# Gate and up weights turned tile by tile during the MLP, kept in DRAM, and loaded plainly in its last block

## The edit

It adds a DRAM buffer wguT. Each rounded gate or up tile (128 rows) is turned on its own by a transposing DMA from wgoA into one of two small SBUF buffers (KVN, and the first third of QSC), and stored from there to wguT in pieces of 128 columns. Eight tiles are turned in the down phase of the first block, 14 ahead of the ninth W2 load of the second block, eight in its down phase, and 14 ahead of the ninth W2 load of the third. In the last block's up phase wguT is loaded by plain DMAs: chunks 4 and 5 into the columns of G1 that held the first three blocks' inputs, chunks 0 to 3 into W1's columns as TensorE finishes with them. The matmuls of the feed-forward read the weights from their new places, and the turned down weights also go to other places, in four transposing DMAs in place of two.

```diff
@@ -97,6 +97,7 @@
     dscr("w2scr", [MLP, D])
     dscr("wgoA", [44 * 128, D])
     dscr("wgoB", [8 * 128, FI])
+    dscr("wguT", [12 * 128, 4096])
     dscr("x2scr", [T, D])
 
     with contextlib.ExitStack() as ctx:
@@ -163,6 +164,8 @@
         a_tr = [sig(f"a_block_transposed{i}", 16) for i in range(QC)]
         xr_ld = [sig(f"x_block_reloaded{i}", 16) for i in range(QC)]
         ft_ld = [sig(f"ffn_chunk_transposed{i}", 16) for i in range(6)]
+        tile_tr = [sig(f"weight_tile_transposed{i}", 16) for i in range(2)]
+        tile_st = [sig(f"transposed_tile_stored{i}", 16) for i in range(2)]
         fd_ld = sig("ffn_down_transposed", 16)
         xq_tr = [sig(f"ffn_input_transposed{i}", 16) for i in range(2)]
         hq_tr = sig("ffn_hidden_transposed", 16)
@@ -259,13 +262,25 @@
         CHUNKS = [(c, 512 if c < 5 else 256) for c in range(6)]
         THIRDS = [(0, 1024), (1, 1024), (2, 768)]
 
-        def gate_up(c, up):
-            base, w = (32768 + c * 8192, 512) if c < 4 else ((0, 512) if c == 4 else (8192, 256))
-            return BIG[:, base + up * 8 * w:base + (up + 1) * 8 * w].rearrange("p (f n) -> p f n", n=w)
-
-        def down(k2):
-            b = 12288 + k2 * 1024 if k2 < 20 else 65536 + (k2 - 20) * 1024
-            return BIG[:, b:b + 1024]
+        def gate_up(c, up, ft):
+
+            if c < 4:
+                return blk(G4 if ft < 4 else GV, ft % 4, MLP, c * 1024 + up * 512, c * 1024 + up * 512 + 512)
+            at, w = (up * 512, 512) if c == 4 else (1024 + up * 256, 256)
+            return blk(G1, ft, T, at, at + w)
+
+        def down(k2, half):
+            if k2 < 16:
+                return blk(G3, k2, 1024, half * 512, half * 512 + 512)
+            if k2 < 18:
+                return BIG[:, 65536 + (k2 - 16) * 1024 + half * 512:65536 + (k2 - 16) * 1024 + half * 512 + 512]
+            return blk(G1, 2 * (k2 - 18) + half, T, 1536, 2048)
+
+        def scratch(c, up):
+            w = CHUNKS[c][1]
+            return dram["wguT"][(2 * c + up) * 128:(2 * c + up + 1) * 128, 0:8 * w].rearrange("p (f n) -> p f n", n=w)
+
+        TURN = [KVN[:, :], QSC[:, 0:1024]]
 
         XQT = [KVN[:, :], BIG[:, 67584:68608]]
         HT = BIG[:, 69632:72448]
@@ -431,18 +446,18 @@
                     e.wait_ge(ft_ld[c].at("ffn"))
                     e.wait_ge(ac.at("ffn", "silu", i - 2) if i >= 2 else dv.at("mlp", "sum", 12 + (0, 1, 3)[i]))
                     chain([PS[b][:, 0:w]], [XQT[tt % 2][:, ft * 128:ft * 128 + 128] for ft in range(FT)],
-                          [[gate_up(c, 0)[:, ft, :]] for ft in range(FT)]).then_inc(*mm.inc("ffn", "g", i))
+                          [[gate_up(c, 0, ft)] for ft in range(FT)]).then_inc(*mm.inc("ffn", "g", i))
                     if i >= 2:
                         e.wait_ge(dv.at("ffn", "h", i - 2))
                     chain([PS[b + 1][:, 0:w]], [XQT[tt % 2][:, ft * 128:ft * 128 + 128] for ft in range(FT)],
-                          [[gate_up(c, 1)[:, ft, :]] for ft in range(FT)]).then_inc(*mm.inc("ffn", "u", i))
+                          [[gate_up(c, 1, ft)] for ft in range(FT)]).then_inc(*mm.inc("ffn", "u", i))
 
             def downs(tt):
                 e.wait_ge(hq_tr.at("ffn", tt))
                 e.wait_ge(fd_ld.at("ffn"))
                 e.wait_ge(dv.at("ffn", "sum", tt - 1) if tt else dv.at("mlp", "sum", 14))
                 chain([PS[4][:, :], PS[5][:, :]], [HT[:, k2 * 128:k2 * 128 + 128] for k2 in range(22)],
-                      [[down(k2)[:, 0:512], down(k2)[:, 512:1024]] for k2 in range(22)]).then_inc(*mm.inc("ffn", "d", tt))
+                      [[down(k2, 0), down(k2, 1)] for k2 in range(22)]).then_inc(*mm.inc("ffn", "d", tt))
             gates(0)
             for tt in range(1, TT):
                 gates(tt)
@@ -987,6 +1002,7 @@
                 weight_tiles(tiles[3:])
                 if tc == QC - 1:
                     e.wait_ge(pl.at("result", 67))
+                    e.wait_ge(tile_st[1].at(43))
                     quant_input(0)
                 for j in range(4):
                     tt = tc * 4 + j
@@ -1277,10 +1293,37 @@
                 e.wait_ge(dv.at("na", "ln", tt))
                 turned(G1, tt, blk(G2, tt, D), a_tr[tt // 4], "all")
 
+            def turn_tile(k):
+                e.wait_ge(qw_st[k % 2].at(k))
+                if k >= 2:
+                    e.wait_ge(tile_st[k % 2].at(k - 2))
+                elif k == 0:
+                    e.wait_ge(mm.at("num", TT - 1))
+                h.dma_start_transpose(out=TURN[k % 2].rearrange("p (f n) -> p f n", n=128),
+                                      in_=dram["wgoA"][k * 128:(k + 1) * 128, :]).then_inc(*tile_tr[k % 2].inc(k))
+
+            def keep_tile(k):
+                e.wait_ge(tile_tr[k % 2].at(k))
+                up, c, j = k // 22, k % 22 // 4, k % 22 % 4
+                h.dma_start(out=scratch(c, up)[:, :, j * 128:j * 128 + 128], in_=TURN[k % 2].rearrange("p (f n) -> p f n", n=128)
+                            ).then_inc(*tile_st[k % 2].inc(k))
+
+            def turn_tiles(k0, k1):
+                for k in range(k0, k1):
+                    turn_tile(k)
+                    if k:
+                        keep_tile(k - 1)
+
             def chunk(c, up):
-                w = CHUNKS[c][1]
-                r0 = up * FI + c * 512
-                h.dma_start_transpose(out=gate_up(c, up), in_=dram["wgoA"][r0:r0 + w, :]).then_inc(*ft_ld[c].inc("ffn"))
+                if c < 4:
+                    at = c * 1024 + up * 512
+                    for i, buf in enumerate((G4, GV[:, 0:16384])):
+                        h.dma_start(out=buf.rearrange("p (f n) -> p f n", n=MLP)[:, :, at:at + 512],
+                                    in_=scratch(c, up)[:, 4 * i:4 * i + 4, :]).then_inc(*ft_ld[c].inc("ffn"))
+                else:
+                    at, w = (up * 512, 512) if c == 4 else (1024 + up * 256, 256)
+                    h.dma_start(out=G1.rearrange("p (f n) -> p f n", n=T)[:, :, at:at + w], in_=scratch(c, up)
+                                ).then_inc(*ft_ld[c].inc("ffn"))
 
             def input_tile(tt):
                 e.wait_ge(dv.at("ffn", "xq", tt))
@@ -1288,25 +1331,45 @@
                     e.wait_ge(mm.at("ffn", "u", (tt - 2) * 6 + 5))
                 h.dma_start_transpose(out=XQT[tt % 2].rearrange("p (f n) -> p f n", n=128), in_=rot(0)
                                       ).then_inc(*xq_tr[tt % 2].inc("ffn", tt))
-            for tc in range(QC):
-                for k2 in range(0 if tc else 8, 32):
+            for k2 in range(8, 32):
+                w2_in(0, k2)
+                if k2 % 3 == 1:
+                    turn_tiles(k2 // 3 - 3, k2 // 3 - 2)
+            for tc in range(1, QC):
+                for k2 in range(8):
                     w2_in(tc, k2)
-
-                    if tc == QC - 1 and k2 >= 8 and k2 % 2:
-                        if k2 == 9:
-                            e.wait_ge(mm.at("mlp", "up", 127))
-                            for k in (42, 43):
-                                e.wait_ge(qw_st[k % 2].at(k))
-                        chunk((k2 - 9) // 4, (k2 - 9) // 2 % 2)
+                if tc == 1:
+                    turn_tiles(8, 22)
+                elif tc == 2:
+                    turn_tiles(30, 44)
+                    keep_tile(43)
+                else:
+                    e.wait_ge(mm.at("mlp", "down", 2, 0))
+                    for k in (42, 43):
+                        e.wait_ge(tile_st[k % 2].at(k))
+                    for c in (4, 5):
+                        for up in range(2):
+                            chunk(c, up)
+                    for c in range(4):
+                        for up in range(2):
+                            e.wait_ge(mm.at("mlp", "up", 99 + 8 * c + 4 * up))
+                            chunk(c, up)
+                for k2 in range(8, 32):
+                    w2_in(tc, k2)
+                    if tc == 1 and k2 % 3 == 1:
+                        turn_tiles(k2 // 3 + 19, k2 // 3 + 20)
             input_tile(0)
             e.wait_ge(mm.at("mlp", "down", QC - 1, 34))
             input_tile(1)
             for k in (66, 67):
                 e.wait_ge(qw_st[k % 2].at(k))
-            h.dma_start_transpose(out=BIG[:, 12288:32768].rearrange("p (k n) -> p k n", n=1024),
-                                  in_=dram["wgoB"][:, 0:2560]).then_inc(*fd_ld.inc())
+            h.dma_start_transpose(out=G3.rearrange("p (k n) -> p k n", n=1024), in_=dram["wgoB"][:, 0:2048]
+                                  ).then_inc(*fd_ld.inc())
             h.dma_start_transpose(out=BIG[:, 65536:67584].rearrange("p (k n) -> p k n", n=1024),
-                                  in_=dram["wgoB"][:, 2560:2816]).then_inc(*fd_ld.inc("ffn"))
+                                  in_=dram["wgoB"][:, 2048:2304]).then_inc(*fd_ld.inc())
+            for half in range(2):
+                h.dma_start_transpose(out=G1.rearrange("p (k n) -> p k n", n=2 * T)[:, :, half * T + 1536:half * T + 2048],
```

(1 more changed line is left out.)

## What the kernel has to compute

```python
h = a + (jax.nn.gelu(a @ W1 + b1, approximate=False) @ W2 + b2)
x = _layernorm(x + (h + x_in))

xq = fp4_quant_dequant(x); wq = fp4_quant_dequant(w)     # each linear
gate = fp4_linear(x, w_gate)      # w_gate, w_up: 2816 x 1024
y = fp4_linear(x, w_up)
h = jax.nn.silu(gate) * y
return fp4_linear(h, w_down)      # w_down: 1024 x 2816
```

## The kernel as it stood

| what | value |
|---|---|
| time, median of 2 runs | 2321.81 us (2318.26 to 2325.36) |
| the profiled execution's own time | 2325.68 us |
| span of its slowest core | 2324.1 us |
| PE busy | 2024.7 us (87%) |
| DVE, ACT, POOL busy | 1339.4, 782.4, 393.1 us |
| chain that ended last | PE 52%, DVE 15%, ACT 9%, DMA queue of SyncE 9% |
| of it, the transposing DMAs of wgoA (L1283) | 3% |
| PE waiting for W2 (L408) from 400 to 1015 us | 33.7 us, 17 times |

### One profiled run, no edit

How to read it: one execution, slowest core, us unless ns; L and a number is a source line. 1 busy time by engine, 2 the same in 40 slices (tenths; PEclk the granted TensorE clock), 3 DMA queues, 4 the chain that set the end, 5 groups by cost and what they waited for, 6 DMA issues and landing times.

```text
span 2324.1 us, 29751 instructions; the slowest of 8 cores (2270.4 to 2324.1 us)
## 1 busy us (share of the span) xinstructions
PE 2024.7 (87%) x10108; PEld 854.6 (37%) x10108; DVE 1339.4 (58%) x2249; ACT 782.4 (34%) x1107; POOL 393.1 (17%) x529
## 2 busy tenths in 40 slices
PE   5696899698999998689999999979988989898777
PEld 1232334343444443234444444434432222233333
DVE  2475766364664736177888888834334444356665
ACT  1362333471433323011222211200038889622222
POOL 5121234004351504100000000100013232400000
PEclk9898999899999999878899999989999999999889
DMA  9988358739372637971222211390020000181001
GB/s 146 163 113 114 73 113 180 161 53 255 124 219 87 204 93 164 248 145 22 44 44 44 40 39 35 62 193 20 1 37 1 1 1 1 26 165 28 37 37 73
DMA packets 279796, 209.33 MB, mean 90 GB/s; under 512 B 224224, under 2 KB 228576, under 8 KB 278112
## 3 DMA queue, kind: packets, MB, share of 16 engines
q1 hardware_dynamic: 241632, 104.63, 22.0%
q0 software_dynamic: 38016, 102.80, 21.2%
HBM read 174.36 MB, written 38.27 MB: 91 GB/s over the span
## 4 chain that ended last, share of the span: by engine, by line
PE 52%; DVE 15%; ACT 9%; SPq 9%; issue 6%; DMA 6%; POOL 2%; DVEq 1%; ACTq 0%; POOLq 0%
PE ps L287 40%; ACT BIG L687 7%; PE ps L408 7%; SPq L1258 5%; SPq L1283 3%; DVE BST L774 3%; DMA BIG<-BIG 3%; DVE BIG L1080 2%; PE ps L499 1%; DMA BIG<-w2scr 1%; PE ps L291 1%; PE ps L482 1%; POOL BIG L1242 1%; DVE QSC L969 1%; DVE QG L961 1%
## 5 line engine op out<-in xcount | busy, mean ns | idle before, releaser
L287 PE MATMUL ps<-BIG 128*128 128x512 f16 x5568 | 1265.1, 388 | 187.3 <-ACT BIG L590 40.1
L287 PEld LDWEIGHTS ps<-BIG 128*128 128x128 f16 x5568 | 546.2, 100 | 883.9 <-issue 330.8
L687 ACT ACTIVATE BIG<-ps 128x1024 f16<-128x1024 f32 (+1 forms) x320 | 259.5, 939 | 36.8 <-PE ps L482 36.7
L408 PE MATMUL ps<-BIG 128*128 128x512 f16 x1024 | 235.4, 390 | 39.8 <-DMA BIG<-w2scr 33.7
L1057 DVE RECIPROCAL XST<-ps 128x512 f32<-128x512 f32 x32 | 107.4, 3357 | 170.9 <-PE ps L502 170.2
L287 PE MATMUL ps<-BIG,KVN 128*128 128x512 f16 (+1 forms) x768 | 168.9, 383 | 17.9 <-DVE bct L1019 16.9
L408 PEld LDWEIGHTS ps<-BIG 128*128 128x128 f16 x1024 | 100.4, 100 | 172.5 <-issue 64.4
L499 PE MATMUL ps<-BIG 128*64 128x512 f16 (+3 forms) x640 | 120.7, 371 | 21.1 <-POOL BIG L1242 19.9
L650 ACT ACTIVATE BIG<-ps,consts_f_s 128x512 f16<-128x512 f32 x128 | 87.1, 686 | 153.7 <-PE ps L287 153.1
L774 DVE BATCH_NORM_STATS2 BST<-ps 128x6 f32<-128x512 f32 x128 | 82.9, 690 | 80.5 <-PE ps L291 76.4
L482 PE MATMUL ps<-BIG 64*128 64x512 f16 (+3 forms) x640 | 115.8, 353 | 13.4 <-ACT BIG L687 11.2
(11 more groups left out here) (185 smaller groups left out, 1952.6 us busy)
## 6 DMA issues: line engine op xcount, KB each, us to landing
BIG<-w2scr SPq DMA_DIRECT2D x128, 256.0 KB, 4.5
wgoA<-bct POOLq DMA_DIRECT2D x33, 256.0 KB, 4.1
w2scr<-W POOLq DMA_DIRECT2D x32, 256.0 KB, 7.7
BIG<-W POOLq DMA_DIRECT2D x8, 1024.0 KB, 37.5
y<-BIG SPq DMA_DIRECT2D x16, 512.0 KB, 2.7
XST<-w_gate POOLq DMA_DIRECT2D x12, 512.0 KB, 10.6
BIG<-xT POOLq DMA_DIRECT2D x32, 128.0 KB, 22.9
ROT<-w_gate POOLq DMA_DIRECT2D x8, 512.0 KB, 10.8
```

The source lines that it names most:

```text
L287: last = h.matmul(bank, lhs[j], rhs[j][b], start=(j == 0), stop=(j == n - 1 and extra is None))
L408: last = h.matmul(DB[j][half], blk(G3, k2, 512, j * 128, j * 128 + 128), blk(WAB, k2 % 8, 1024, half * 512, half * 512 + 512), start=(k2 = ...
L687: h.activation(prob(n)[:, :, q0:512], PSW[n % 2][:, :].rearrange("p (h c) -> p h c", c=512)[:, :, q0:512], AF.Exp).then_inc(*ac.inc("attn" ...
```

## On the chip

The kernel now needs 1.1% more time.

The changed kernel is slower: ratio to the kernel before 1.0112, 95% interval 1.0072 to 1.0153, which is 0.0112 x 2323.59 = 26 us, or some 2350 us. (The median of all its 18 runs, 2382.94 us, holds runs in which one die ran at a lower clock; the ratios leave them out, here and in the experiments, so they are what to compare. The kernel before had a median of 2323.59 us beside it.) The forecast was 2301 us, with a range of 2272 to 2345.

A forecast was written before the change was run, and what follows sets the result against it. The prediction took the last down phase's held-up W2 loads as on the path to the end, and the added turns as a serial DMA-queue job: 2322 - 42 + 23 = 2303 us, rounded down to 2301, range 2272 to 2345.

The forecast's parts named there:

- The saving: Last block's down phase: no turning between W2 loads, 96 us to some 57, about -39, perhaps -3 from the clock.
- The plain loads: Last up phase: turned chunks loaded plainly, at a DMA share expected as low as in the others, 0.25; no cost counted.
- The higher clock behind the block: Behind the MLP's last block: a higher clock perhaps gives -3 us.
- The batches of 14: Between blocks one and two, two and three: about 6 us a tile, 84 each, next W2 load 10 late, twice: +20.
- the eight tiles inside each of the first two down phases share a busy DMA: +3: First two down phases: eight tiles turned in each share a busy DMA, +3 us in the sum.
- a turn waits for the store issued just before it: DMA queue's program: one tile costs a turn's issue, 1.3 us, plus a store's landing, estimated at 4.5 to 5.
- The rival in the prediction: Batches: stores land in 8 us, 14 tiles take 130, ring dry 56 us twice, about 2390 us; slower by over 2%: 0.06.

## Review

### Why the prediction was wrong

The forecast was that the change saves about 42 us in and behind the MLP's last block and pays some 23 us for turning the tiles earlier, 2301 us in all. Measured was a slowdown of 1.1% (ratio 1.0112, interval 1.0072 to 1.0153), about 2350 us.

**The main cause of the slowdown** is that 16 of the 44 tiles are turned and stored between the W2 loads of the first two down phases, where those loads set TensorE's pace. With these 16 left out, the other 28 still turned and the last block loading the same bytes, the kernel took 0.9945 of the time of before (0.9901 to 0.9989): the 16 tiles cost 39 us, the whole slowdown of 26 us and more. The first down phase fell with it from 88.9 to 62.6 us, against 62.1 us in the kernel before.

**The saving: right.** That the last down phase would fall from 96 us to about 57, since its transposing DMAs go, held: it went from 94.6 to 58.8 us (medians of eight cores). With no tile turned at all the kernel took 0.9828 of the time of before, 40 us less (25 to 55 by its interval), which is the saving by itself; the forecast had 42. The plain loads that came in its place cost 3 us in the last up phase (61.2 to 63.9 us), which I had at nothing. The higher clock behind the block was to give 3 us. From the first W2 matmul to the end of the last down phase the saving is 459.9 - 426.5 = 33.4 of those 40 us; the other 6 lie within the interval, and no run shows whether the clock gave them.

**The batches of 14: right in mechanism and size.** The forecast was 6 us a tile, W2 loads 10 us late, twice: 20 us. On core 5 the 14 turns of the second block ran from 604.99 to 683.80 us, when the next W2 load was issued: 5.6 us a tile. With these batches alone the second and third down phases took 70.9 and 65.9 us in place of the 57.2 that each took with no tile turned, which is 13.7 + 8.7 = 22.4 us. That it is the wait of a turn for the store just issued was shown by giving the turns four buffers: the third down phase fell from 74.9 us to 57.2.

**The step that failed: "the eight tiles inside each of the first two down phases share a busy DMA: +3".** They cost 39 us. Two things were missed; their prices overlap, so they can't be added up.

- The first down phase had no room. In the kernel before it ran at a DMA share of 1.01 and 276 GB/s (core 5, 514 to 579 us); the forecast called it busy and still priced the added work at almost nothing, with no sum of what the engines had left. The change raised what was moved in it from 17.38 to 21.18 MB; at 276 GB/s these 3.8 MB take 14 us, an estimate that covers half of the 26.8 us by which the phase grew.

  In the trace nearly half of the 26.8 us stands at one place, the first turned tile (this overlaps with the estimate by bytes): it landed 13.8 us after the W2 load before it (13.1 to 14.9 us on the other cores), where in the kernel before W2 loads of the same 256 KB landed 1.8 to 3.3 us apart. TensorE stood still for 12.56 us until the W2 load behind that tile was there. In all it waited 25.3 us in this phase, against 4.5 before, and took 6 us more for the same matmuls, at a granted clock of 0.89 in place of 1.00.

  With four buffers, so with no turn waiting for the newest store, the phase still took 85.0 us; on top of that 81.0 with plain copies in place of the turns, 79.1 without the stores: taking away either kind of work gives back 4 to 6 us only. The first tile's delay stayed in all three (10.9 to 16.1 us over their cores). The second down phase, at a share of 0.74 before, answered step by step: 80.1 us in the changed kernel, 71.0 with four buffers, 65.0 with plain copies, 62.6 without stores, 57.2 with nothing turned at all.
- The order of SyncE's program. I had applied "a turn waits for the store issued just before it" to the batches and not to the single tiles, as three W2 loads stand between. But these are issued in 1.7 us where the queue is free, and the store lands after 4.7 us (median, up to 10.1), so each group of turn, store and three loads takes as long as the store and the issues, 6.4 to 11.6 us on core 5, while TensorE eats its three tiles in 5.34 us. Four buffers, which take this wait away in groups and batches alike, gave 0.9 points of the ratio (1.0112 to 1.0019, the 95% intervals 1.0072 to 1.0153 and 0.9987 to 1.005), and 26 us between the first W2 matmul and the end of the last down phase.

The Trainium skill, "DMA: Bandwidth & Descriptors", section "Anatomy of one DMA", puts most of a fixed cost of about 2 us, for DMAs that GpSimd issues, on the receipt from the written memory. The shortest landing here, 2.8 us for a store that SyncE issued, agrees with such a floor, and the median of 4.7 us shows that it is no more than a floor.

**The rival in the prediction** was that pieces of 256 bytes make a store land in 8 us. They don't: it landed in 4.7 us, within the 4.5 to 5 that the forecast itself used, and with the same bytes in runs of 2 KB in 4.9 us, at a ratio of 1.0109. The Trainium skill, same page, "Specifications", asks for 512 bytes and more per transfer for full rate and names a read-modify-write below. In these two landings this isn't seen. The third down phase did take 65.8 us with whole rows and 74.9 with pieces; no run shows why.

**What stays open**: why one added tile delays SyncE's queue by 13.8 us at the start of the first down phase. It isn't the transposing: a plain copy at the same place landed 12.9 us after the W2 load before it, and TensorE's longest wait was 11.68 us. It isn't the stores: none was issued yet. Two things fit and were not isolated. One is GpSimd's traffic: on core 5 of the kernel before it issues 16 loads of x, 256 KB each, from 505.98 to 530.40 us, so from 8 us before the phase to 16 us into it; the ten issued within it landed after 18.1 us in the median. The other is the number of pieces: packets under 512 bytes in this phase rose from 936 to 16631 with eight turns and the stores, and the plain copies too were written in pieces of 256 bytes (15464 such packets). No run took the other traffic out of that phase, and none moved a tile there in larger pieces; whole rows were tried for the stores alone.

### What to carry to other kernels

Work moved off one crowded stretch is paid for where it goes; read the DMA share of each stretch that receives some, not only of the one that is relieved. Here a stretch at 1.01 lost 27 us to 3.8 MB more, and one at 0.22 took 11.5 MB for 3 us. Look at single landings too: where a side job shares a queue with the loads that set the pace, the load behind it is as late as the side job. And where one engine issues both the loads that set the pace and a side job that waits, count the time of one round, each wait for a landing included, against the time in which the consumer eats that round's loads; more buffers for the side job are the cheap remedy.

### What the runs showed of the hardware that was not expected

- In a phase with a DMA share of 1.05, one turned tile of 256 KB took SyncE's queue 13.8 us from landing to landing, where in the kernel before W2 loads of the same size took 1.8 to 3.3 us; a plain copy in pieces of 256 bytes took 12.9.
- There the queue of SyncE was also held for 16.93 us at the issue of the second turned tile, where a turn's median is 1.24 us, and with plain copies for 14.45 us at the issue of a W2 load, whose issue takes 0.32 us in the kernel before. So a long issue doesn't mark the kind of DMA at which it stands.
- Storing 256 KB as 1024 pieces of 256 bytes landed after 4.7 us in the median, as 128 runs of 2 KB after 4.9 us.
- Plain loads of 11.5 MB in an up phase whose DMA share had been 0.22 raised it to 0.81 and lengthened the phase by about 3 us.
